# One shared inverse-root step for two layer norms in a graph-attention edge loop

### Which function is being tuned?

```python
h = jnp.maximum(_layernorm(x), 0.0)
x = x + hgt(h, node_type, edge_index, edge_type, ...)  # attention over the edges of each target
h = jnp.maximum(_layernorm(x), 0.0)
x = x + two_graph_convs(h, ...)

def _layernorm(x, eps=1e-05):
    m, v = mean(x), var(x)
    return (x - m) / sqrt(v + eps)

# inside hgt, by edge: k, q, v projected with the weights of the node's type, then
att = (q_e * k_rot).sum(-1) * rel_pri[edge_type] / sqrt_dk   # k_rot by relation
# softmax over the edges of a target, weighted sum of msg, gelu, projection, and
res = trans * a + node_inp * (1.0 - a)
normed = layernorm(res) * ln_g[node_type] + ln_b[node_type]
```

### What was edited?

The statistics of the first norm of node group c and of the second norm of group c-3 stand in one tile (`nmv[b]`, halves 0 and 1). Once in two steps GpSimd adds the epsilon to both variances and takes one power over both halves (128x8 in place of two of 128x4). The negated means and the products of scale and mean, the other five GpSimd operations of before, become up to three VectorE operations (`centre`) late in the odd steps. The rows follow later: ScalarE applies the first norm one step later and the second two steps later, VectorE's gain and bias, `gb` on TensorE and `not` on GpSimd come one step later, the stores two steps later, the loop has one more step, and the ring `nx1` has six buffers in place of five.

```diff
--- before.py
+++ after.py
@@ -725,7 +725,7 @@
             lb = lambda n, shape, dt: ctx.enter_context(nc.sbuf_tensor(f"att_{n}", shape, dt))
             lp = lambda n, shape, dt: ctx.enter_context(nc.psum_tensor(f"att_{n}", shape, dt))
             ls, clear = phase_sems("att_")
-            RX, RM, RN, RO, RB = 6, 4, 6, 5, 5
+            RX, RM, RN, RO, RB = 6, 4, 6, 5, 6
             xsd = lb("xsd", [P, RX, 2, RW], F32)
             hh = lb("hh", [P, 2, 2, D], F32)
             hm = lb("hm", [P, 2, 2, TYPES, P], F32)
@@ -744,12 +744,12 @@
             nhs = [lb(f"nhs{b}", [P, NJ, D], F32) for b in range(2)]
             not_ = [lb(f"not{b}", [P, NJ, D], F32) for b in range(2)]
             nst = lb("nst", [P, 2, 2, 6], F32)
-            nmv = [[lb(f"nmv{k}{b}", [P, NJ, 2], F32) for b in range(2)] for k in range(2)]
-            nve = lb("nve", [P, 4, NJ], F32)
-            nrs = [[lb(f"nrs{k}{b}", [P, NJ], F32) for b in range(2)] for k in range(2)]
-            nnm = [[lb(f"nnm{k}{b}", [P, NJ], F32) for b in range(2)] for k in range(2)]
+            nmv = [lb(f"nmv{b}", [P, 2, NJ, 2], F32) for b in range(2)]
+            nve = lb("nve", [P, 2, NJ], F32)
+            nrs = [lb(f"nrs{b}", [P, 2, NJ], F32) for b in range(2)]
+            nnm = [lb(f"nnm{b}", [P, 2, NJ], F32) for b in range(2)]
             nsc = [lb(f"nsc{b}", [P, NJ], F32) for b in range(2)]
-            mh = lb("mh4", [P, NJ], F32)
+            mh = lb("mh4", [P, 2, NJ], F32)
             hT = lp("hT", [P, 4, P], F32)
             tT = lp("tT", [K9, 4, P], F32)
             kvc = lp("kvc", [P, 4, P], F32)
@@ -775,9 +775,9 @@
             not_out = [ls(f"not_out{b}") for b in range(2)]
             nhb_done, c_ready, res_done, gb_ready = ls("nhb_done"), ls("c_ready"), ls("res_done"), ls("gb_ready")
             nst_done, mv1_done, mv2_done = ls("nst_done"), ls("mv1_done"), ls("mv2_done")
-            r1_step, r1_done, r2_step, r2_done = ls("r1_step"), ls("r1_done"), ls("r2_step"), ls("r2_done")
+            ve_done, rs_done, sc_done, r1_done, r2_done = ls("ve_done"), ls("rs_done"), ls("sc_done"), ls("r1_done"), ls("r2_done")
             y_done, x1_step, x1_done, nhs_done, not_done = ls("ny_done"), ls("nx1_step"), ls("nx1_done"), ls("nhs_done"), ls("not_done")
-            STEPS = ET + 14
+            STEPS = ET + 15
 
             def on(k):
                 return 0 <= k < ET
@@ -819,7 +819,7 @@
                             v = k % RX
                             pool.wait_ge(got[v], k // RX * 32 + 32)
                             pool.tensor_copy(ats[:, place_of(k)], xsd[:, v, :, C_SO:C_IDX + 1]).then_inc(ats_ready, 1)
-                        u = s - 5
+                        u = s - 6
                         if on(u):
                             g, j0 = u // 2, u % 2 * 2
                             js = slice(j0, j0 + len(tiles_of(u)))
@@ -829,36 +829,23 @@
                             pool.tensor_tensor(not_[g % 2][:, js], nx1[g % RB][:, js],
                                                rb2_all[:].rearrange("p (o d) -> p o d", o=1).to_broadcast([P, len(tiles_of(u)), D]),
                                                ALU.add).then_inc(not_done, 1)
-                        g = (s - 2) // 2
-                        if s % 2 == 0 and og(g):
-                            b = g % 2
-                            pool.wait_ge(mv1_done, 2 * g + 2)
-                            if g >= 1:
-                                pool.wait_ge(r1_done, g)
-                            if g >= 2:
-                                pool.wait_ge(y_done, 2 * (g - 1))
-                            pool.tensor_scalar(nve[:, 2], nmv[0][b][:, :, 0], -1.0, None, ALU.mult).then_inc(r1_step, 1)
-                            pool.tensor_scalar(nve[:, 0], nmv[0][b][:, :, 1], EPS, None, ALU.add).then_inc(r1_step, 1)
-                            pool.wait_ge(r1_step, 3 * g + 2)
-                            pool.tensor_tensor(nrs[0][b][:], nve[:, 0], mh[:], ALU.pow).then_inc(r1_step, 1)
-                            pool.wait_ge(r1_step, 3 * g + 3)
-                            pool.tensor_tensor(nnm[0][b][:], nve[:, 2], nrs[0][b][:], ALU.mult).then_inc(r1_done, 1)
-                        g = (s - 7) // 2
-                        if s % 2 == 1 and og(g):
-                            b = g % 2
-                            pool.wait_ge(mv2_done, 2 * g + 2)
-                            if g >= 1:
-                                pool.wait_ge(r2_done, g)
-                            if g >= 2:
-                                pool.wait_ge(nhs_done, 2 * (g - 1))
-                            pool.tensor_scalar(nve[:, 3], nmv[1][b][:, :, 0], -1.0, None, ALU.mult).then_inc(r2_step, 1)
-                            pool.tensor_scalar(nve[:, 1], nmv[1][b][:, :, 1], EPS, None, ALU.add).then_inc(r2_step, 1)
-                            pool.wait_ge(r2_step, 4 * g + 2)
-                            pool.tensor_tensor(nrs[1][b][:], nve[:, 1], mh[:], ALU.pow).then_inc(r2_step, 1)
-                            pool.wait_ge(r2_step, 4 * g + 3)
-                            pool.tensor_tensor(nsc[b][:], nrs[1][b][:], nxr[g % RN][:, :, C_SO], ALU.mult).then_inc(r2_step, 1)
-                            pool.wait_ge(r2_step, 4 * g + 4)
-                            pool.tensor_tensor(nnm[1][b][:], nve[:, 3], nsc[b][:], ALU.mult).then_inc(r2_done, 1)
+                        c = (s - 2) // 2
+                        if s % 2 == 0 and 0 <= c < NGR + 3:
+                            b = c % 2
+                            if og(c):
+                                pool.wait_ge(mv1_done, 2 * c + 2)
+                            if og(c - 3):
+                                pool.wait_ge(mv2_done, 2 * (c - 3) + 2)
+                            if c >= 1:
+                                pool.wait_ge(rs_done, c)
+                            pool.tensor_scalar(nve[:], nmv[b][:, :, :, 1], EPS, None, ALU.add).then_inc(ve_done, 1)
+                            if c >= 2:
+                                pool.wait_ge(r1_done, min(c - 1, NGR))
+                                pool.wait_ge(y_done, 2 * min(c - 1, NGR))
+                            if og(c - 5):
+                                pool.wait_ge(r2_done, c - 4)
+                            pool.wait_ge(ve_done, c + 1)
+                            pool.tensor_tensor(nrs[b][:], nve[:], mh[:], ALU.pow).then_inc(rs_done, 1)
 
                 @block.sync
                 def _(sp):
@@ -904,13 +891,13 @@
                             sp.dma_start(xd_rows[n * P:(n + 1) * P], xsd[:, v, 1, 0:NW]).then_inc(spilled[v], 16)
                         if s % 2 == 0 and og(s // 2 + 1):
                             node_load(s // 2 + 1)
-                        g = (s - 7) // 2
+                        g = (s - 9) // 2
                         if s % 2 == 1 and og(g):
                             n0, j = g * NJ * P, jn(g)
                             sp.wait_ge(not_done, 2 * g + 2)
                             rows = (min(N, n0 + j * P) - n0) // j
                             sp.dma_start(out[n0:n0 + rows * j].rearrange("(p j) d -> p j d", j=j), not_[g % 2][0:rows, 0:j]).then_inc(not_out[g % 2], 16)
-                        g = (s - 10) // 2
+                        g = (s - 12) // 2
                         if s % 2 == 0 and og(g):
                             n0, j = g * NJ * P, jn(g)
                             sp.wait_ge(nhs_done, 2 * g + 2)
@@ -967,16 +954,16 @@
                             if k >= 3:
                                 act.wait_ge(prod_ready, k - 2)
                             nc.scalar.activation(qT[:, k % 3], qp[:, 0], ACT.Copy).then_inc(q_ready, 1)
-                        u = s - 3
+                        u = s - 4
                         if on(u):
                             g = u // 2
                             act.wait_ge(r1_done, g + 1)
                             for i in tiles_of(u):
                                 j = u % 2 * 2 + i
-                                m = nc.scalar.activation(nx1[g % RB][:, j], nx1[g % RB][:, j], ACT.Identity, bias=nnm[0][g % 2][:, j:j + 1],
-                                                         scale=nrs[0][g % 2][:, j:j + 1])
+                                m = nc.scalar.activation(nx1[g % RB][:, j], nx1[g % RB][:, j], ACT.Identity, bias=nnm[g % 2][:, 0, j:j + 1],
+                                                         scale=nrs[g % 2][:, 0, j:j + 1])
                             m.then_inc(y_done, 1)
-                        u = s - 8
+                        u = s - 10
                         if on(u):
                             g = u // 2
                             act.wait_ge(r2_done, g + 1)
@@ -984,8 +971,8 @@
                                 act.wait_ge(nhs_out[g % 2], g // 2 * 16)
                             for i in tiles_of(u):
                                 j = u % 2 * 2 + i
```

(38 more changed lines are left out.)

### Where does the old version spend its time?

How to read it: one execution, slowest core, us unless ns; L and a number is a source line. 1 busy time by engine, 2 the same in 40 slices (tenths; PEclk the granted TensorE clock), 3 DMA queues, 4 the chain that set the end, 5 groups by cost and what they waited for, 6 DMA issues and landing times. The chain is left out here.

```text
span 3027.0 us, 48868 instructions
## 1 busy us (share of the span) xinstructions
PE 1950.6 (64%) x12706; PEld 1508.0 (50%) x12706; DVE 2036.2 (67%) x6764; ACT 1137.9 (38%) x3211; POOL 1841.0 (61%) x2417
## 2 busy tenths in 40 slices
PE   4620005999999989999999368778757773333332
PEld 1100004888888888888888334444434542222221
DVE  7985556778778777877777677877755554333333
ACT  0000004666556666656665235455542221111111
POOL 0002326777777777777777134545447776777776
PEclk9975557999999999999999678989875555555555
DMA  2006765665566556666555134444434443222222
GB/s 49 0 21 225 254 215 132 154 158 158 152 158 154 154 153 159 156 158 154 152 154 152 41 94 120 124 127 118 130 87 135 131 129 82 71 71 70 71 70 53
DMA packets 400270, 374.38 MB, mean 124 GB/s; under 512 B 60254, under 2 KB 342269, under 8 KB 397032
## 3 DMA queue, kind: packets, MB, share of 16 engines
q1 hardware_dynamic: 360856, 276.76, 33.9%
q0 software_dynamic: 31360, 64.76, 9.4%
q10 hardware_dynamic: 7806, 29.98, 2.4%
HBM read 227.43 MB, written 147.13 MB: 124 GB/s over the span
## 5 line engine op out<-in xcount | busy, mean ns | idle before, releaser
L814 POOL DMA_INDIRECT att_xsd<-xt,ends_i x392 | 404.0, 1031 | 177.5 <-issue 148.9
L1674 DVE TENSOR_TENSOR_SCAN conv_sT<-keep,conv_sT,conv_pT 128x128 f32<-128x128 bf16 x390 | 187.1, 480 | 385.1 <-PE conv_pT L1649 384.6
L1649 PE MATMUL conv_pT<-ident,conv_row 128*128 128x128 f32 x392 | 181.7, 463 | 406.2 <-ACT conv_row L1634 328.8
L1649 PEld LDWEIGHTS conv_pT<-ident,conv_row 128*128 128x128 f32 x392 | 73.9, 189 | 497.6 <-ACT conv_row L1634 385.3
L1008 PE MATMUL att_kvc<-att_hm,w_kv 128*128 128x128 f32 x2352 | 295.5, 275 | 0.0
L1359 POOL TENSOR_TENSOR edge_glm<-edge_gl,edge_mask 128x1536 f32<-128x1536 f32 (+1 forms) x56 | 153.2, 2736 | 214.2 <-PE edge_pc L1450 207.4
L976 ACT ACTIVATE att_nx<-att_nx,att_nnm,att_nrs 128x128 f32<-128x128 f32 x391 | 170.4, 482 | 299.3 <-POOL att_nnm L845 299.3
L1008 PEld LDWEIGHTS att_kvc<-att_hm,w_kv 128*128 128x128 f32 x2352 | 279.7, 193 | 0.0
L952 ACT ACTIVATE att_nhb<-att_nxr 128x128 f32<-128x128 f32 x391 | 168.6, 478 | 277.5 <-DMA att_nxr<-xt 277.5
L1655 PE MATMUL conv_pm<-w,conv_sT 128*128 128x128 f32 x784 | 258.6, 433 | 12.0 <-DVE conv_res L1681 11.3
L1102 DVE TENSOR_TENSOR att_kvm<-att_kvc,att_rel_in 128x1024 f32<-128x1024 f32 x196 | 240.0, 1225 | 31.4 <-PE att_kvc L1021 8.5
(11 more groups left out here) (242 smaller groups left out, 5010.1 us busy)
## 6 DMA issues: line engine op xcount, KB each, us to landing
att_mask_in_t<-type_row SPq DMA_DIRECT2D x196, 192.0 KB
xt<-xr ACTq DMA_DIRECT2D x23, 1224.0 KB
att_nxr<-xt SPq DMA_DIRECT2D x97, 262.0 KB
att_rel_in<-rel_row SPq DMA_DIRECT2D x196, 128.0 KB, 3.3
out_dram<-att_not SPq DMA_DIRECT2D x97, 256.0 KB, 3.1
ta<-att_nhs SPq DMA_DIRECT2D x97, 256.0 KB
xr<-in_x_dram SPq DMA_DIRECT2D x22, 1088.0 KB
xd_rows<-att_xsd SPq DMA_DIRECT2D x196, 65.5 KB, 3.6
```

The lines of the kernel that those rows point to most:

```text
L814: pool.indirect_dma_start(out=xsd[:, v, k, :], out_offset=None, in_=xt, in_offset=bass.IndirectOffsetOnAxis(ap=ends_i[:, n, k:k + 1], axis ...
L1649: nc.tensor.transpose(pT[:, n % 2, 0:P], row[:, n % R], ident[:]).then_inc(t_ready, 1)
L1674: dve.tensor_tensor_scan(sT[:, n % R], keep[:, n * P:(n + 1) * P], pT[:, n % 2, 0:P], before, ALU.mult, ALU.add).then_inc(s_ready, 1)
```

### How fast was the old version?

| what | value |
|---|---|
| time, median of 3 | 3028.99 us (3028.13 to 3030.84) |
| profiled execution: time, span | 3028.7 us, 3027.0 us |
| mean granted TensorE clock | 0.769 |
| busy over the whole span: PE, DVE, ACT, POOL | 64%, 67%, 38%, 61% |
| busy from 800 to 1200 us, of 400 us: PE, DVE, ACT, POOL | 369.2, 313.9, 245.4, 314.7 us |
| granted TensorE clock from 800 to 1200 us | 0.93 to 0.95 |

### What happened to the run time?

Change in run time: -5.8%.

The changed kernel took 2854.57 us (median of 8 runs, 2852.69 to 2856.28) against 3029.44 us before: a ratio of 0.9423, 95% interval 0.9413 to 0.9434, or 174.9 us less.

The account below looks back on a forecast made before the run. GpSimd was taken to set the attention loop's pace, with VectorE and TensorE capping the gain at 5.4 us a step: 0.75 us less over 196 steps, 147 us, minus about 5 for the drain, gives 2887 us, range 2845 to 2935.

Parts of the forecast that it names:

- GpSimd sets the pace: In the attention loop, GpSimd issues two gathers a step; 130 in 400 us are 65 steps of 6.15 us.
- ScalarE's wait for the scales is only the channel: In the attention loop, ScalarE, and behind it TensorE and VectorE, wait for the scales that GpSimd makes; no size given.
- Size of the new power: GpSimd's one power over eight columns: 1.67 us, by a straight line from 1.05 at four and 3.07 at 17.
- What GpSimd is left with: GpSimd in the attention loop falls by about 2.3 us per two steps, to about 10.0, or 5.0 a step.
- The new limit: In the attention loop, VectorE's unstalled large products 5.45 us apart, TensorE nearly full; 5.4 us a step taken, 0.75 less.
- The drain: The attention loop's one additional drain step costs about 5 us.
- The strongest way to the other side: VectorE, in order behind GpSimd's power, stalls 2 us per pair of steps: about 3080 us; chance of slower 0.03.

### Why was the prediction right, and which terms were off?

The prediction said that the kernel would be faster, 2887 us with a range of 2845 to 2935; 2854.6 was measured. The main cause of the gain is that GpSimd was the engine that set the pace of the attention loop, at 12.2 us per two steps, and that the change cut its work to 8.8 us, below the 10.4 us that TensorE needs. A step of the loop went from 6.09 to 5.19 us, and that is all of the 174.9 us.

- **GpSimd sets the pace: right, and shown from both sides.** With nothing but the two powers left out of the old kernel, and the rows as early as they were, the time fell to 2852.9 us. With two idle powers put into the changed kernel (3.23 us per two steps), its later rows untouched, it rose to 3016 us, 12.0 us per two steps. Each is a single run, but the times of each kernel that ran more often lie within 9 us of each other.
- **ScalarE's wait for the scales is only the channel: right.** With the rows one step later and GpSimd's work as it was, ScalarE's wait for the first norm's scales fell from 102.5 to 42.4 us in 400 us, and the time stayed (3028.1 us, ratio 0.9996, interval 0.9986 to 1.0006). How the channel worked is seen in the timeline of the kernel before:

```profile
896.06 0.88 ACT L976 ACTIVATE att_nx<-att_nx,att_nnm,att_nrs 128x128 f32<-128x128 f32 x2 [3.12 <-POOL att_nnm L845]
...
898.27 0.59 PE L1047 MATMUL att_tT<-ident,att_xsd 128*9 128x128 f32 x2 [1.52 <-ACT att_typesT L938]
898.65 1.92 PE L1057 MATMUL att_keyp<-att_kvm,rel_k 128*128 128x128 f32 x8
```

  ScalarE stands 3.12 us for GpSimd's offset, its next copy (`typesT`) is late, and TensorE stands 1.52 us for that copy. The eight matmuls that follow take 1.92 us where 1.05 is usual: the granted clock was 1.00 (2.4 GHz) while TensorE was busy before that stop, and 0.50 (1.2 GHz) from 899 to 901.5 us, after it.
- **Size of the new power: right.** The straight line through powers of four and of 17 columns gave 1.67 us for eight columns; 1.675 was measured.
- **What GpSimd is left with: too much by 1.2 us.** The sum gave 10.0 us per two steps, the runs 8.8. The statistics fell as reckoned, by 2.3 us: from two blocks of 2.17 and 2.23 us (medians from 800 to 1200 us) to one of 2.09. What was left out is the gathers: four of them with the idle time ahead went from 4 x (1.033 + 0.469) = 6.0 us to 4 x (0.997 + 0.242) = 5.0 us. Before, two of the four stood some 0.60 us behind a small product; in the changed kernel they stand 0.19 us behind the power and 0.16 us behind the bias addition. This error cost nothing, since the forecast was capped by the other engines' pace, as the kernel is.
- **The new limit: this term was mis-sized.** The prediction took 5.4 us a step, from two of VectorE's large products (`att_kvm`, one per step) that were 5.45 us apart "where nothing stalled them". 5.19 was measured, on average over the loop. The step from which the 5.4 came had been stalled, by the very wait that was to go. In the timeline of the kernel before:

```profile
904.62 1.23 DVE L1102 TENSOR_TENSOR att_kvm<-att_kvc,att_rel_in 128x1024 f32<-128x1024 f32 x1
...
908.25 0.88 ACT L976 ACTIVATE att_nx<-att_nx,att_nnm,att_nrs 128x128 f32<-128x128 f32 x2 [3.03 <-POOL att_nnm L845]
...
909.96 0.36 ACT L938 ACTIVATE att_typesT<-att_tT 9x256 bf16<-9x256 f32 x1
...
910.43 0.12 PEld L1047 LDWEIGHTS att_tT<-ident,att_xsd 128*9 128x9 f32 x2 [0.29 <-issue]
```

  The product at 904.62 was followed by the next at 909.82 us, 5.20 us later, and this was the undisturbed step. The 5.45 us are those from 909.82 to 915.27, and in that step TensorE stood 0.29 us: ScalarE had stood 3.03 us for GpSimd, and its copy ended only at 910.32. The profile names no releaser for the 0.29 us; that it was this copy is read from the times. 0.2 us over 196 steps are some 40 us. Against it stands a step before of 6.09 us, not 6.15 (12 us), so two errors partly made up for each other. The sum with the measured terms is 196 x 0.90 = 176 us where the prediction had 147.
- **The drain: too dear.** The one drain step more was put at 5 us. From the last large product to the next stage's first long operation it was 15.6 us before (1683.95 to 1699.56) and 17.5 after (1510.16 to 1527.61): under 2 us more. With the 29 us of the step this is the 32 us by which the forecast was too high.
- **The strongest way to the other side did not come.** The prediction feared that VectorE, now in order behind GpSimd's power, would stall 2 us in each pair of steps (about 3080 us). VectorE had no wait for the power in its rows from 800 to 1200 us; a power that ended at 905.20 us was first read at 912.83, more than a step later.

TensorE as the new limit rests on the trace and on elimination: it is 100% busy at clock 1.00 with no wait, and three kernels whose GpSimd and VectorE work differs (the changed one, the one with its products back on GpSimd, and the old one without its powers; VectorE 91% to 96% busy, GpSimd 71% to 83%) took 2853 to 2858 us. No run changed TensorE's own work, so this limit is argued and not shown by a run. By its weight loads, which the Trainium skill (Perfetto Trace Analysis, Identifying the Most-Contended Engine) wants read, beside the share of peak FLOPs, in place of matmul time, TensorE went from 84% to 93%.

The same section of the Trainium skill calls the engine with the highest occupancy the most contended and says to optimize it first. In the loop before, that rule misleads: GpSimd was 79% busy, VectorE 78% and TensorE's weight loads 84%, and GpSimd was the limit. Its missing fifth was gaps and not waits: mostly 0.3 to 0.6 us ahead of a gather, and about 0.08 us ahead of each of the nine small operations.

### What carries over to other kernels?

An engine is full when its start-to-start times add up to the step and its gaps are no longer where another engine is named than where none is, whatever its busy share; a GpSimd that issues gathers and makes small operations gets there at 79%. Before giving consumers more slack, ask whether the producer has time left: slack moved the wait from ScalarE to TensorE and gained nothing, while less work on the producer gained all. Read the floor that a change will meet from the shortest undisturbed steps of the old trace, and look upstream of a step before calling it undisturbed.

### What did the runs show of the hardware beyond what was expected?

- A power on GpSimd is priced by the column: 1047 ns at four columns, 1675 at eight, 3072 at 17, about 155 ns a column and 0.42 us fixed, by these three. Joining two powers of four saves 0.42 us per two steps; the rest of the 3.4 us that GpSimd lost came from the small operations (about 1.9) and from the gathers (1.0).
- The gap ahead of a gather goes with what GpSimd did just before, and is steady (medians from 800 to 1200 us). Behind a product of 0.20 us it was 0.58 to 0.61 us, in all four kernels that have one there; behind a power of over 1.6 us 0.18 or 0.19; behind the 0.72 us bias addition 0.16; and behind another gather 0.30. The gather's own span does not follow from that: it was 1.11 us behind the product in the kernel before and behind the power alike, but 1.31 behind the product in the kernel with the products put back on GpSimd. Why, no run shows. The Trainium skill (Perfetto Trace Analysis, GPSIMD Engine Instruction) says to time GpSimd by start-to-start spacing, not by the reported spans. The traces agree: in the changed kernel with two more powers that spacing gave the pace of the loop (12.00 to 12.24 us in single pairs of steps from 898 to 934 us, 12.01 on average over the loop), while the spans cover 91% of the time there and 79% in the kernel before.
